# A transformer layer on eight cores: inputs laid out by partition, and a quad's last products set inside the next quad's first scores

## The chip, the cores and the metric

The kernel runs on the 8 cores of one Trainium2 chip, the same program on each with its own slice of the queries. Times are device microseconds of the slowest core. Engines are named PE (TensorE), DVE (VectorE), ACT (ScalarE), POOL (GpSimd) and SP (SyncE, which here issues every DMA).

## The reference, cut to what matters

```python
x = x + layernorm(attn(layernorm(x), Wq, Wkv, null_kv, Wout))
x = x + layernorm(ffn(layernorm(x), gate_w, w1, w2, w3, sw1, sw2, sw3))

# attn: 16 heads of 64, one shared key/value head, keys = values, causal
q   = (x @ Wq) * 64 ** -0.5
kv  = concat([null_kv, x @ Wkv])
out = softmax(causal(q @ kv.T)) @ kv @ Wout
# ffn: top 2 of 8 experts (softmax gate) of width 352, plus a shared expert of width 192
y   = sum_e comb[:, e] * ((silu(x @ w1[e]) * (x @ w3[e])) @ w2[e]) + shared(x)
```

x is (2, 1024, 128) in float32.

## The kernel before, in words

A batch entry has 1,024 tokens and is shared by four cores; each core owns every fourth token (256 queries, `x_own`) and reads all 1,024 as keys (`x_keys`, in an order of its own).

**Start.** SP loads the keys in three pieces (tiles 0 and 1, tiles 2 and 3, tiles 4 to 7; `KEYS_AT_A_TIME`, line 434), then the constants with the identity (`wide_f`), the query weights, masks and the rest, all down one queue. DVE takes statistics of the keys (line 1267), and only when those of all three pieces are issued does it compute scales (lines 1273, 1275) and normalize (line 1288; ACT does two of the eight tiles). Meanwhile PE multiplies a constant with itself (`keep_warm`, line 950). PE then transposes the eight tiles (line 960), makes keys and queries with weights split in a high and a low part (lines 965, 779), and POOL makes the low parts of the weights (line 476).

**Attention.** The heads go in four quads of four heads. A quad is cut in steps over tiles of keys: 6 steps in quads 0 and 3, 5 in quads 1 and 2. `score(s)` makes the scores of a step from a high and a low product (lines 837, 841) and adds masks (line 865); ACT takes exponentials (lines 662, 669); `weigh(s)` multiplies them with the values (lines 893, 900) into the one bank `o_ps`; POOL sums exponentials for the denominators (lines 419, 513). The maxima come a quad ahead: `maximum_unit` (line 794) makes rough scores in 14 units, DVE reduces them (lines 1188, 1192, 1199), PE turns them (`turn_maxima`, line 802), and DVE spreads them as rows of `q_hi` (`spread_rows`, line 1213). The low product of a quad's first step reads those rows. Units, next queries, turned maxima and denominators (`denominators`, line 808) share three banks in rotation (`misc`), in the order written in `FILL`: a bank is taken again only when its reader is done. `make` issues what `FILL` gives a step. PE's order is fixed by the loop at line 1022: for the last step of a quad the order is fill, the next quad's first score, this quad's last products.

**After attention** come the projection (line 941), two norms, the gate, the experts (lines 1098, 545, 728, 1111) and the end.

Of the kernel before, what the change touches and what calls it, by code (L numbers as in the profile page):

```python
# [15 lines left out]
P = 128  # L16
# [45 lines left out]
def sandwich_layer(nc, x_own, x_keys, wq, wide_f, wide_b, wout, w_up, sw2, w2, select, out):  # L62
# [5 lines left out]

    TOK, D = x_own.shape
    N = x_keys.shape[0]  # L70
    DH = 64
    HEADS = wq.shape[1] // DH
    QH = 4
    QUADS = HEADS // QH
    PAIRS = HEADS // 2
# [6 lines left out]
    SHID = sw2.shape[0]  # L82
    HID = w2.shape[0] // E
    K_SCALE = float(DH) ** -0.5
# [125 lines left out]
    with ExitStack() as ctx:  # L210
# [211 lines left out]
        @block.sync  # L422
        def _(sp):
            def move_queries(q):

                sp.wait_ge(q_high, 2 * (q + 1))
                if q >= 2:

                    sp.wait_ge(scores_ready, start[q - 1])
                sp.dma_start(q_hi[0:DH, q % 2, :].bitcast(F32), q_split[0:DH, q % QB, :].bitcast(F32)  # L430
                             ).then_inc(q_moved[q - 1], 16)

            for loaded, (t0, t1) in zip(keys_loaded, KEYS_AT_A_TIME):
                sp.dma_start(xk_sb[:, t0:t1, :], x_keys[t0 * P:t1 * P, :].rearrange("(t p) d -> p t d", p=P)
                             ).then_inc(loaded, 16)
            sp.dma_start(wide_sb[:], wide_f).then_inc(wide_loaded, 16)
            sp.dma_start(wq_raw[:, 0:QW], wq[:, 0:QW]).then_inc(wq_loaded, 16)
            sp.dma_start(wideb_sb[:], wide_b).then_inc(masks_loaded, 16)
            sp.dma_start(wq_raw[:, QW:], wq[:, QW:]).then_inc(wq_rest_loaded, 16)
            for c in range(NCHUNK):  # L440
                if c == 1:
                    sp.dma_start(x_sb[:], x_own.rearrange("(t p) d -> p t d", p=P)).then_inc(own_loaded, 16)
                    sp.dma_start(wout_sb[:], wout.rearrange("(p k) n -> k p n", k=P)).then_inc(wout_loaded, 16)
                    sp.dma_start(sel_raw, select.rearrange("e g n -> e (g n)")).then_inc(sel_loaded, 16)
                if c == NRAW:
                    for i in SHARED:
                        c0, rows, _ = PIECES[i]
                        sp.dma_start(down_w[0:rows, i, :], sw2[c0:c0 + rows, :]).then_inc(down_loaded, 16)
                    sp.dma_start(down_w[:, min(gated):max(gated) + 1, :], w2.rearrange("(i p) d -> p i d", p=P)
                                 ).then_inc(down_loaded, 16)  # L450
# [16 lines left out]
        def _(pool):  # L467
# [288 lines left out]
        def _(pe):  # L756
# [54 lines left out]

            def score(s):
                q, parts = steps[s]
# [177 lines left out]

# [15 lines left out]
            turn_maxima(0)  # L1007
            weigh(0)
            weigh(1)
# [12 lines left out]
            for s, (q, _) in enumerate(steps):  # L1022
                pos, last = place[s], s == start[q + 1] - 1
                if last:

                    make(q, pos, slice(None))
                if s + 1 < S and s + 1 >= BLOCK_STEPS:
                    score(s + 1)
                if not last:
                    make(q, pos, slice(0, 2))  # L1030
                for n in WEIGH_AT[pos] if 0 < q < QUADS - 1 else (pos,):
                    if BLOCK_STEPS <= start[q] + n < S - 1:
                        weigh(start[q] + n)
                if not last:
                    make(q, pos, slice(2, None))
# [118 lines left out]
        def _(dve):  # L1154
# [61 lines left out]

            def normalize(n, bank, cols, pairs, tokens, source, copied):

                small = slice(cols.start // 32, cols.stop // 32)
                dve.wait_ge(den_filled, n + 1)  # L1220
                dve.transpose(den_t[:, cols], bank[:, cols]).then_inc(den_turned, 1)
                dve.wait_ge(den_turned, n + 1)
# [10 lines left out]
                if n == 0:  # L1233
# [4 lines left out]
                                  ALU.mult).then_inc(o_done, 1)  # L1238

            def normalize_quad(q):  # L1240
                normalize(q, misc[:, use_no["den", q, 0] % MB, :], slice(0, HALF), slice(2 * q, 2 * q + 2),
                          slice(0, TOK), o_sb[:, q % 2, :], True)

            def normalize_block(t):
                half = slice(t * HALF // 2, (t + 1) * HALF // 2)
                normalize(QUADS - 1 + t, DEN_LAST, half, slice(PAIRS - 2, PAIRS), slice(t * P, (t + 1) * P),
                          O_BANKS[t][:, half], False)
# [62 lines left out]
            for q in range(QUADS - 1):  # L1310
# [7 lines left out]
                work = [use for pos, made in sorted(fill_of(q).items()) for use in made]  # L1318
                for use in [use for use in work if use[0] == ("den" if q else "q")]:

                    work.remove(use)
                    work.append(use)
                for kind, of, i in work:
# [9 lines left out]
                    elif kind == "den":  # L1333
                        normalize_quad(of)

# [20 lines left out]
            link(dve.tensor_scalar(take_mean[:], ident, -1.0 / D, None, ALU.add))  # L1356

            normalize_quad(QUADS - 2)
            for s in range(LQ + BLOCK_STEPS, S - 1):
# [142 lines left out]
```

## Time and profile before

| | |
|---|---|
| median of 3 runs | 127.59 us (127.52, 127.59, 129.07) |
| the profiled execution | 128.82 us, span of its slowest core 127.0 us |
| spans of the cores | 123.0 to 127.0 us |
| PE busy | 117.0 us (92%) |
| DVE, POOL, ACT busy | 91.0, 79.9, 77.6 us |

The profile is one execution, seen on its slowest core unless a row says otherwise. A row of a timeline gives its start, its duration, engine, line, operation, what it writes and reads, the number of instructions merged, and in brackets the idle time before it with what ended that. PE's durations overlap: what a matmul costs in a row of matmuls is the distance between starts. The chain of waits follows the last instruction back to what released it.

### The profile page before, as it was taken

What the parts mean: (1) busy time and instruction counts of PE and PEld (TensorE: products, weight loads), DVE (VectorE), ACT (ScalarE), POOL (GpSimd) and SP (SyncE); (2) the same over time, 40 slices, a digit from 0 to 9 for tenths busy, and PEclk for the clock granted to TensorE, in tenths of its full rate; (3) what the DMA queues carried; (4) which work ended last, traced back from release to release, by engine and by line L of the source; (5) the groups of instructions that cost most, each with busy time, mean ns of one, the idle gap of its engine ahead of it and who ended that gap; (6) DMA issues with size and microseconds to landing.
All of it is one profiled execution on the core that took longest, in us unless ns stands there. A gap on an engine that the chain in (4) does not pass through costs nothing.

```text
span 127.0 us, 2343 instructions; the slowest of 8 cores (123.0 to 127.0 us)
## 1 busy us (share of the span) xinstructions
PE 117.0 (92%) x788; PEld 83.9 (66%) x788; DVE 91.0 (72%) x251; ACT 77.6 (61%) x166; POOL 79.9 (63%) x82
## 2 busy tenths in 40 slices
PE   6995999899999999999999999999989999999960
PEld 2333656767775675546754665879489999988950
DVE  5528588576869868793838994786548488999923
ACT  4017894757559647236685426164859899965681
POOL 6003691097998899990999629149090699957800
PEclk9999997799999999999999999999999999999998
DMA  3899999728404070210000000000000000000001
GB/s 77 174 219 276 251 212 320 212 48 209 104 0 121 8 203 1 45 40 0 5 0 0 0 0 0 8 0 0 0 5 0 0 0 0 5 3 0 0 0 41
DMA packets 6703, 8.21 MB, mean 65 GB/s; under 512 B 412, under 2 KB 5596, under 8 KB 6692
## 3 DMA queue, kind: packets, MB, share of 16 engines
q1 hardware_dynamic: 6692, 8.07, 25.6%
q8 instruction: 6, 0.10, 0.3%
q14 instruction: 5, 0.04, 0.1%
HBM read 7.15 MB, written 0.13 MB: 57 GB/s over the span
## 4 chain that ended last, share of the span: by engine, by line
PE 60%; POOL 11%; DVE 9%; issue 7%; DMA 5%; ACT 4%; POOLq 1%; SPq 1%; DVEq 0%
PE o_ps L893 11%; POOL probs L545 11%; PE misc L794 9%; PE scores L841 8%; PE scores L837 7%; DMA xk_sb<-x_keys 5%; PE scores L1098 4%; PE misc L893 3%; PE misc L808 2%; DVE q_hi L1213 2%; PE misc L779 2%; PE scores L865 2%; PE misc L941 2%; DVE misc L1188 2%; PE scores L950 1%
## 5 line engine op out<-in xcount | busy, mean ns | idle before, releaser
L419 POOL TENSOR_TENSOR psums<-psums,probs 128x512 f32<-128x512 f32 (+6 forms) x27 | 29.9, 1108 | 9.8 <-ACT probs L669 3.5
L669 ACT ACTIVATE probs<-scores 128x512 f32<-128x512 f32 (+3 forms) x20 | 15.3, 768 | 14.7 <-PE scores L865 7.8
L545 POOL TENSOR_TENSOR probs<-probs,comb_wide 128x256 f32<-128x256 f32 x22 | 18.5, 873 | 6.6 <-ACT comb_wide L740 4.5
L1188 DVE CUSTOM_DVE_ANT_0 misc<-misc,wideb_sb 128x258 f32<-128x258 f32 (+2 forms) x32 | 14.6, 470 | 9.3 <-PE misc L794 9.2
L480 POOL TENSOR_TENSOR wu_lo<-wu_raw,wu_hi 128x752 fp32r<-128x752 f32 x8 | 14.3, 1787 | 4.4 <-ACT wu_hi L584 4.4
L837 PE MATMUL scores<-q_split,keys_both 128*128 128x512 f32 (+3 forms) x48 | 16.5, 376 | 0.0
L841 PE MATMUL scores<-q_hi,keys_both 128*128 128x512 f32 (+3 forms) x48 | 15.7, 368 | 0.7 <-DVE q_hi L1213 0.6
L1404 DVE TENSOR_TENSOR q_split<-probs,q_hi 128x256 fp32r<-128x256 f32 (+1 forms) x24 | 14.9, 643 | 1.2 <-ACT q_hi L728 1.2
L1192 DVE TENSOR_REDUCE m_part<-misc 128x1 f32<-128x384 f32 (+2 forms) x24 | 12.9, 552 | 1.0 <-PE misc L794 0.9
L794 PE MATMUL misc<-keys_both,q_split 128*128 128x258 f32 (+5 forms) x42 | 11.6, 362 | 0.6 <-DVE m_part L1188 0.6
L893 PE MATMUL o_ps<-probs,v_sb 128*64 128x256 f32 (+6 forms) x108 | 12.0, 352 | 0.0
L662 ACT ACTIVATE psums<-scores 128x512 f32<-128x512 f32 (+1 forms) x6 | 4.4, 740 | 11.6 <-PE scores L865 7.4
L728 ACT ACTIVATE q_hi<-probs 128x256 fp32r<-128x256 f32 (+1 forms) x24 | 9.6, 418 | 3.0 <-POOL probs L545 2.9
L841 PEld LDWEIGHTS scores<-q_hi,keys_both 128*128 128x128 f32 x48 | 9.4, 200 | 3.1 <-issue 1.6
L837 PEld LDWEIGHTS scores<-q_split,keys_both 128*128 128x128 f32 x48 | 9.1, 197 | 2.0 <-issue 0.8
L1098 PE MATMUL scores<-xo_hi,wu_hi 128*128 128x256 f32 (+1 forms) x46 | 9.6, 290 | 0.8 <-DVE probs L1398 0.4
L1398 DVE TENSOR_TENSOR probs<-xk_sb,scores 128x256 f32<-128x256 f32 (+1 forms) x23 | 9.2, 410 | 1.4 <-ACT xk_sb L717 1.4
L950 PE MATMUL misc<-key_scale 128*128 128x512 bf16 x27 | 9.1, 508 | 1.0 <-POOL eps_sb L469 1.0
L893 PEld LDWEIGHTS o_ps<-probs,v_sb 128*64 128x64 f32 x108 | 6.5, 136 | 4.7 <-issue 2.9
L794 PEld LDWEIGHTS misc<-keys_both,q_split 128*128 128x128 f32 x42 | 6.6, 189 | 4.3 <-issue 2.4
L717 ACT ACTIVATE xk_sb<-scores 128x256 f32<-128x256 f32 (+1 forms) x23 | 8.6, 381 | 1.1 <-DVE probs L1398 0.8
L1098 PE MATMUL scores<-xo_hi,wu_lo 128*128 128x256 f32 (+1 forms) x46 | 9.1, 279 | 0.0
(195 smaller groups left out, 261.8 us busy)
## 6 DMA issues: line engine op xcount, KB each, us to landing
wu_raw<-w_up SPq DMA_DIRECT2D x8, 376.0 KB, 6.7
q_hi<-q_split SPq DMA_DIRECT2D x3, 256.0 KB, 4.7
wout_sb<-wout SPq DMA_DIRECT2D x1, 512.0 KB, 10.5
heads_out<-select SPq DMA_DIRECT2D x1, 504.0 KB
psums<-wq SPq DMA_DIRECT2D x1, 384.0 KB, 7.6
xk_sb<-x_keys SPq DMA_DIRECT2D x2, 128.0 KB, 3.0
xk_sb<-x_keys SPq DMA_DIRECT2D x1, 256.0 KB, 6.8
wideb_sb<-wide_b SPq DMA_DIRECT2D x1, 168.5 KB, 6.5
```

Source lines behind the costliest of these rows:

```text
L419: eng.tensor_tensor(acc, acc, probs[:, step_no[s] % NPB, off:off + w], ALU.add).then_inc(summed, 1)
L480: pool.tensor_tensor(wu_lo[:, :, chunk(c)], wu_raw[:, c % NRAW, :, :], wu_hi[:, :, chunk(c)].bitcast(F32), ALU.subtract).then_inc(up_low, 1)
L545: pool.tensor_tensor(hidden[0:rows, i % NH, :], hidden[0:rows, i % NH, :], comb_wide[0:rows, gate, :], ALU.mult).then_inc(scaled, 1)
L669: done = act.activation(probs[:, step_no[s] % NPB, 0:total(parts) - first], step_cols(s)[:, first:total(parts)], ACT.Exp)
L794: mm = pe.matmul(bank[:, 0:n], queries_now[:, g * P:(g + 1) * P], k_hi[:, c0:c0 + n], start=True, stop=True)
L837: pe.matmul(dst, k_hi[:, kb * P:(kb + 1) * P], q_split[:, q % QB, cols], start=first, stop=False, skip_group_check=True)
L841: return pe.matmul(dst, k_lo[:, kb * P:(kb + 1) * P], q_hi[:, par, cols], start=False, stop=True, skip_group_check=True)
L893: mm = pe.matmul(bank[odd * DH:(odd + 1) * DH, dst], v_sb[:, kb, :], parity_of(src, odd), start=kb == 0 and (t0 == 0 or q == QUADS - 1), s ...
L1098: mm = pe.matmul(up_bank(i)[0:rows, m, :], weights[:, m, c0:c0 + rows], tokens[:], start=m == 0 and weights is wu_hi and tokens is xo_hi, ...
L1188: dve.tensor_tensor_reduce(out=bank, in0=bank, in1=maskn[:, 3 * P + 2 - n:], scale=1.0, scalar=LOWEST, op0=ALU.add, op1=ALU.max, accum_out ...
L1192: dve.tensor_reduce(part, bank, AX_X, ALU.max).then_inc(unit_max, 1)
L1404: dve.tensor_tensor(hidden_lo[0:rows, i % NHS, :], hidden[0:rows, i % NH, :], hidden_hi[0:rows, i % NHS, :].bitcast(F32), ALU.subtract).th ...
```

## The change: what it does

- **Layout.** `x_own`, `x_keys`, `wout` and `w2` are arranged on the host so that what one partition receives is contiguous in memory (keys: 1,024 bytes per partition in the first two pieces, 2,048 in the third, in place of runs of 512).
- **Warm-up.** 16 matmuls in place of 24; then 4 behind the arrival of the second piece of keys and 8 behind the third. One more of the same behind each of the units 4, 7 and 8 of quad 0.
- **POOL.** The low part of the key weights waits for all of DVE's normalized tiles, not for half of them.
- **Quad 0.** `weigh(0)` stands before the last maximum unit, not behind the second quad's queries.
- **Quad boundary.** What the last step of a quad makes (turned maxima) and its last products stand between the high and the low products of the next quad's first score.
- **Fill.** In quads 1 and 2 the denominators of the quad before move from step 3 to step 0, behind that step's products, with a fifth unit beside them; the turned maxima move from step 3 to step 4. DVE's work on the denominators is cut in two: it turns them at once and normalizes behind the quad's other work.

```diff
-    WARM = (24, 3, 3, 8)
-    FILL = {0: ["max"] * 4, 1: ["max"] * 4 + ["q"], 2: ["max"] * 5, 3: ["max", "den", "mt"], 4: []}
+    WARM = (16, 3, 3, 8)
+    WARM_LOADED, WARM_UNITS = (0, 4, 8), (4, 7, 8)
+    FILL = {0: ["max", "max", "den", "max", "max", "max"], 1: ["max"] * 3 + ["q"], 2: ["max"] * 5, 3: ["max"], 4: ["mt"]}
...
-                sp.dma_start(xk_sb[:, t0:t1, :], x_keys[t0 * P:t1 * P, :].rearrange("(t p) d -> p t d", p=P)
+                sp.dma_start(xk_sb[:, t0:t1, :], x_keys[:, t0 * D:t1 * D].rearrange("p (t d) -> p t d", d=D)
...
-            pool.wait_ge(norm_done, len(tiles_of("dve")) // 2)
+            pool.wait_ge(norm_done, len(tiles_of("dve")))
             low(1, wkv_lo[:], wkv_raw, wkv_hi[:])
-            pool.wait_ge(norm_done, len(tiles_of("dve")))
...
-            def score(s):
+            def score(s, meanwhile=None):
...
                     for part in made:
                         high(*part)
+                    if meanwhile:
+                        meanwhile()
                     if q == 0:
                         pe.wait_ge(kv_low, 1 if pos == 0 else 2)
...
             keep_warm(WARM[0], misc[:, MB - 1, :])
+            for loaded, n in zip(keys_loaded, WARM_LOADED):
+                pe.wait_ge(loaded, 16)
+                keep_warm(n, misc[:, MB - 1, :])
...
             for i in range(U):
+                if i == U - 1:
+                    weigh(0)
                 maximum_unit(0, i)
...
+                if i in WARM_UNITS:
+                    keep_warm(1, scores[:, 0, 1, :])
...
-                if last:
-
+
+                def weigh_steps():
+                    for n in WEIGH_AT[pos] if 0 < q < QUADS - 1 else (pos,):
+                        if BLOCK_STEPS <= start[q] + n < S - 1:
+                            weigh(start[q] + n)
+
+                def end_of_quad():
                     make(q, pos, slice(None))
-                if s + 1 < S and s + 1 >= BLOCK_STEPS:
-                    score(s + 1)
-                if not last:
+                    weigh_steps()
+
+                if last and s + 1 < S:
+                    score(s + 1, end_of_quad)
+                elif not last:
+                    if s + 1 >= BLOCK_STEPS:
+                        score(s + 1)
                     make(q, pos, slice(0, 2))
-                for n in WEIGH_AT[pos] if 0 < q < QUADS - 1 else (pos,):
-                    if BLOCK_STEPS <= start[q] + n < S - 1:
-                        weigh(start[q] + n)
-                if not last:
+                    weigh_steps()
                     make(q, pos, slice(2, None))
...
-                for use in [use for use in work if use[0] == ("den" if q else "q")]:
+                for use in [use for use in work if use[0] == "q" and q == 0]:
...
                     elif kind == "den":
-                        normalize_quad(of)
+                        turn_quad(of)
+                if q:
+                    normalize_quad(q - 1)
```

## Rows read from the trace of the kernel before

**Rows 1.** The page: the chain of waits of core 1, by line.
```profile
PE o_ps L893 11%; POOL probs L545 11%; PE misc L794 9%; PE scores L841 8%; PE scores L837 7%; DMA xk_sb<-x_keys 5%; PE scores L1098 4%; PE misc L893 3%; PE misc L808 2%; DVE q_hi L1213 2%; PE misc L779 2%; PE scores L865 2%; PE misc L941 2%
```

**Rows 2.** Spans of three of the cores, with the mean granted clock.
```profile
core 0: 123.1 us, clock 0.994
core 1: 127.0 us, clock 0.984
...
core 5: 123.3 us, clock 0.998
```

**Rows 3.** Timeline of core 1: third piece of keys, first key product, first weighing.
```profile
8.57 0.87 DVE L1267 BATCH_NORM_STATS2 stats<-xk_sb 128x6 f32<-128x128 f32 x4 [3.02 <-DMA xk_sb<-x_keys]
...
12.46 0.48 PE L965 MATMUL scores<-early,wkv_hi 128*128 128x512 f32 x1
...
26.27 0.65 PE L893 MATMUL o_ps<-psums,v_sb 128*64 128x256 f32 x4
```

**Rows 4.** The same of core 0, with DVE's shifts and POOL's first low part.
```profile
6.11 0.87 DVE L1267 BATCH_NORM_STATS2 stats<-xk_sb 128x6 f32<-128x128 f32 x4 [1.06 <-DMA xk_sb<-x_keys]
...
7.09 0.16 DVE L1275 SCALAR_TENSOR_TENSOR shift<-mv,rstd 128x4 f32<-128x4 f32 x1
...
8.37 0.46 POOL L476 TENSOR_TENSOR wkv_lo<-wide_sb,wkv_hi 128x128 fp32r<-128x128 f32 x1 [5.61 <-DVE xn L1288]
8.40 0.43 DVE L1275 SCALAR_TENSOR_TENSOR shift<-mv,rstd 128x4 f32<-128x4 f32 x1
...
9.99 0.47 PE L965 MATMUL scores<-early,wkv_hi 128*128 128x512 f32 x1
...
22.26 0.65 PE L893 MATMUL o_ps<-psums,v_sb 128*64 128x256 f32 x4
```

**Rows 5.** Timeline of core 5: warm-up, transposes, first key product.
```profile
3.08 6.11 PE L950 MATMUL misc<-key_scale 128*128 128x512 bf16 x19
...
9.03 1.04 PE L960 MATMUL scores<-wide_sb,xn 128*128 128x128 f32 x8
...
10.41 0.47 PE L965 MATMUL scores<-early,wkv_hi 128*128 128x512 f32 x1 [0.34 <-ACT early L570]
```

**Rows 6.** Chain of waits, core 1: eight warm-up matmuls late in the kernel.
```profile
90.41 1.73 PE scores L950 x8
```

**Rows 7.** Stretch of core 1: length, busy time (count) by engine, PEclk, DMA share, GB/s.
```profile
2.00:4.00 2.00, 2.00 (x7) 0.66 (x5) 1.67 (x9) 0.22 (x2) 0.75 (x1) 1.00 0.80 178
```

**Rows 8.** Stretch of core 1 with the clock down.
```profile
20.50:24.00 3.50, 3.50 (x15) 3.05 (x15) 1.94 (x6) 1.00 (x3) 0.21 (x1) 0.51 1.02 293
```

**Rows 9.** Stretches of core 3 before and after its clock fell.
```profile
8.00:11.00 3.00, 0.75 (x4) 0.48 (x4) 2.69 (x16) 1.39 (x5) 0.46 (x1) 1.00 0.95 264
11.00:14.50 3.50, 3.21 (x9) 2.34 (x10) 2.13 (x5) 2.49 (x6) 1.33 (x2) 0.51 0.97 242
```

**Rows 10.** Timeline, PE on core 1: boundary of quads 0 and 1, and a later unit.
```profile
37.72 0.39 PE L802 MATMUL misc<-wide_sb,m_all 128*8 128x128 f32 x2
38.03 0.73 PE L837 MATMUL scores<-q_split,keys_both 128*128 128x512 f32 x2
38.98 1.01 PE L841 MATMUL scores<-q_hi,keys_both 128*128 128x512 f32 x2 [0.21 <-DVE q_hi L1213]
39.83 0.23 PE L865 MATMUL scores<-wideb_sb 128*128 128x128 bf16 x1
...
45.79 0.44 PE L794 MATMUL misc<-keys_both,q_split 128*128 128x384 f32 x1 [0.29 <-DVE m_part L1188]
```

**Rows 11.** Timeline, DVE on core 1: boundaries of quads 0 and 1, and 1 and 2.
```profile
38.14 1.29 DVE L1213 TENSOR_TENSOR q_hi<-misc,wide_sb 8x512 fp32r<-8x512 f32 x2 [1.13 <-PE misc L802]
...
53.04 0.18 DVE L1199 TENSOR_REDUCE m_all<-m_part 128x8 f32<-128x24 f32 x1
...
55.11 0.72 DVE L1221 STREAM_TRANSPOSE den_t<-misc 128x512 f32<-128x512 f32 x1
```

**Rows 12.** Timeline, POOL on core 1: quad 0's sums are done.
```profile
41.25 0.26 POOL L513 TENSOR_TENSOR psums<-psums,probs_edge 8x32 f32<-8x32 f32 x1
```

More of the change, by code:

```diff
@@ L62, in sandwich_layer @@
 def sandwich_layer(nc, x_own, x_keys, wq, wide_f, wide_b, wout, w_up, sw2, w2, select, out):
-    TOK, D = x_own.shape
-    N = x_keys.shape[0]
+    TOK, D = out.shape
+    N = x_keys.shape[1] // D * P
     DH = 64
@@ L82, in sandwich_layer @@
     SHID = sw2.shape[0]
-    HID = w2.shape[0] // E
+    HID = w2.shape[1] // D * P // E
     K_SCALE = float(DH) ** -0.5
@@ L441, in _ @@
                 if c == 1:
-                    sp.dma_start(x_sb[:], x_own.rearrange("(t p) d -> p t d", p=P)).then_inc(own_loaded, 16)
-                    sp.dma_start(wout_sb[:], wout.rearrange("(p k) n -> k p n", k=P)).then_inc(wout_loaded, 16)
+                    sp.dma_start(x_sb[:], x_own.rearrange("p (t d) -> p t d", d=D)).then_inc(own_loaded, 16)
+                    sp.dma_start(wout_sb[:], wout.rearrange("k (p n) -> k p n", n=D)).then_inc(wout_loaded, 16)
                     sp.dma_start(sel_raw, select.rearrange("e g n -> e (g n)")).then_inc(sel_loaded, 16)
@@ L448, in _ @@
                         sp.dma_start(down_w[0:rows, i, :], sw2[c0:c0 + rows, :]).then_inc(down_loaded, 16)
-                    sp.dma_start(down_w[:, min(gated):max(gated) + 1, :], w2.rearrange("(i p) d -> p i d", p=P)
+                    sp.dma_start(down_w[:, min(gated):max(gated) + 1, :], w2.rearrange("p (i d) -> p i d", d=D)
                                  ).then_inc(down_loaded, 16)
@@ L1007, in _ @@
             turn_maxima(0)
-            weigh(0)
             weigh(1)
@@ L1215, in spread_rows, with turn_denominators, normalize @@
                                   ).then_inc(rows_ready, 1)
-            def normalize(n, bank, cols, pairs, tokens, source, copied):
-                small = slice(cols.start // 32, cols.stop // 32)
+            def turn_denominators(n, bank, cols):
                 dve.wait_ge(den_filled, n + 1)
                 dve.transpose(den_t[:, cols], bank[:, cols]).then_inc(den_turned, 1)
+            def normalize(n, cols, pairs, tokens, source, copied):
+                small = slice(cols.start // 32, cols.stop // 32)
                 dve.wait_ge(den_turned, n + 1)
@@ L1238, in normalize, with turn_quad @@
                                   ALU.mult).then_inc(o_done, 1)
+            def turn_quad(q):
+                turn_denominators(q, misc[:, use_no["den", q, 0] % MB, :], slice(0, HALF))
             def normalize_quad(q):
-                normalize(q, misc[:, use_no["den", q, 0] % MB, :], slice(0, HALF), slice(2 * q, 2 * q + 2),
-                          slice(0, TOK), o_sb[:, q % 2, :], True)
+                normalize(q, slice(0, HALF), slice(2 * q, 2 * q + 2), slice(0, TOK), o_sb[:, q % 2, :], True)
             def normalize_block(t):
                 half = slice(t * HALF // 2, (t + 1) * HALF // 2)
-                normalize(QUADS - 1 + t, DEN_LAST, half, slice(PAIRS - 2, PAIRS), slice(t * P, (t + 1) * P),
+                turn_denominators(QUADS - 1 + t, DEN_LAST, half)
+                normalize(QUADS - 1 + t, half, slice(PAIRS - 2, PAIRS), slice(t * P, (t + 1) * P),
                           O_BANKS[t][:, half], False)
@@ L1356, in _ @@
             link(dve.tensor_scalar(take_mean[:], ident, -1.0 / D, None, ALU.add))
+            turn_quad(QUADS - 2)
             normalize_quad(QUADS - 2)
@@ L1449, with rows_together @@
             select[half + owner, g, np.arange(P)] = 1
+    def rows_together(a):
+        return np.ascontiguousarray(a.reshape(-1, P, a.shape[1]).transpose(1, 0, 2).reshape(P, -1))
     same = {
         "wq": np.asarray(L0_attn_Wq),
-        "wide_f": None, "wide_b": None, "wout": np.asarray(L0_attn_Wout),
+        "wide_f": None, "wide_b": None, "wout": rows_together(np.asarray(L0_attn_Wout)),
         "w_up": np.ascontiguousarray(np.stack([side_by_side(L0_ffn_sw1, L0_ffn_w1),
                                                side_by_side(L0_ffn_sw3, L0_ffn_w3)], axis=1)),
-        "sw2": np.asarray(L0_ffn_sw2), "w2": np.asarray(L0_ffn_w2).reshape(E * HID, D), "select": select,
+        "sw2": np.asarray(L0_ffn_sw2), "w2": rows_together(np.asarray(L0_ffn_w2).reshape(E * HID, D)), "select": select,
     }
@@ L1486 @@
         in_maps.append({
-            "x_own": np.ascontiguousarray(x[b, c::per]), "x_keys": x[b, order], **same,
+            "x_own": rows_together(x[b, c::per]), "x_keys": rows_together(x[b, order]), **same,
             "wide_b": wide(spans_b, [(0, np.eye(P)), (0, mask_t), (0, mask_n), (0, mask_e)], bf16),
```

## The prediction

> **What bounds the kernel now.** I read first the page's chain of waits, to see which work sets the end: it runs mostly over PE's attention work (lines 893, 794, 841, 837), and 5% of it is the transfer of the keys [rows 1]. Second the spans of the cores, because the metric is the slowest one: core 1 took 127.0 us and core 0 123.1, for the same program [rows 2]. Third the timelines of single cores, to see where they part. On core 1 DVE idled 3.02 us for the third piece of keys and began its statistics at 8.57; the first key product stood at 12.46 [rows 3]. On core 0 the two stood at 6.11 and 9.99 [rows 4]. The distance is the same on both, 3.89 and 3.88 us: until then the arrival of the keys sets everything. On core 5 it did not. Its warm-up of 24 matmuls ended only at 9.19, its transposes began at 9.03 (ends are modelled) and its key product stood at 10.41, 1.38 us after [rows 5]. So a start is the later of "keys plus 3.9" and "end of warm-up plus 1.4".
>
> From the first key product to the end it is 123.1 - 9.99 = 113.1 us on core 0, 123.3 - 10.41 = 112.9 on core 5 and 127.0 - 12.46 = 114.5 on core 1 [rows 2 to 5]. Core 1's extra is the clock: its granted clock was 0.51 from 20.5 to 24.0 us [rows 8], that is PE at 1.2 instead of 2.4 GHz for nearly all of it. From key product to first weighing core 1 took 26.27 - 12.46 = 13.81 us and core 0 22.26 - 9.99 = 12.27 [rows 3, 4]: the fall cost 1.5 us.
>
> **The base.** The profiled execution took 128.82 us with a span of 127.0, so 1.8 lie around the span. It is 1.2 above the median of 127.59, whose slowest span was then about 125.8. I build the new slowest core from its parts and add 1.8, and do not carry core 1's late keys over to the median.
>
> **Layout.** It changes no byte count. Between 2 and 4 us, where runs of 512 bytes flow, the DMA engines moved 178 GB/s at a share of 0.80, so 222 at full share [rows 7]; between 20.5 and 24, where longer runs make up most, 293 at 1.02, so 287 [rows 8]. By these the 512 KB of keys need 1.8 us in place of 2.4. But core 1's keys came 2.5 us after core 0's with the same runs [rows 3, 4], and that spread is no matter of run length alone. Bounds: nothing, to all of core 1's lag and the 0.6, 3.1 us; I take 1.0 for the late cores, nearer the rate's 0.6 than the spread. The Trainium skill (DMA: Bandwidth & Descriptors, Specifications) gives 512 bytes as the smallest transfer for line rate, so by it the layout brings nothing; the first rival has that. The other loads laid out anew have their readers far behind: the first of them is read after 40 us, and if it were late only DVE's reductions for the projection would move. SP's queue keeps its order.
>
> **Warm-up.** 28 matmuls come ahead of the transposes in place of 24. With the clock up one costs 1.73 / 8 = 0.216 us [rows 6]. A core whose clock rises late, like core 5, is held until 9.03 + 4 x 0.216 = 9.9, and its key product moves from 10.41 to 11.3 [rows 5]. With the keys in by 7.5 us that is the latest core: keys at 7.5 give 11.4 by the 3.9, or 11.1 with the next item. So the slowest start goes from 12.46 in this profile (about 11.4 in a median run) to 11.3. The four and eight matmuls behind the arrivals fill the idle PE that core 3 shows: 0.75 us busy from 8 to 11, then clock 0.51 [rows 9]; the three single ones stand where PE waits for DVE's maxima and cost nothing on the path (0.65 if that cover were gone). I take it that the slowest core keeps its clock: -1.5 for cores like core 1, 0 for cores like core 5. The remainder is 112.9. Bounds: 112.9 to 114.5.
>
> **POOL.** On core 0 DVE's second shift took 0.43 us beside POOL's first low part, the first one 0.16 alone [rows 4]. Moved, it gives back 0.27 and then stands behind the normalization with 0.46, beside the transposes; PE and ACT wait for it at most 0.1. A gain of 0 to 0.3 where the keys bind, none where the warm-up binds. Taken: 0.
>
> **weigh(0) earlier.** It fills some 0.6 us in which PE waits for maxima. But ACT's exponentials of step 0 end only then, so the last unit, the second quad's queries, ACT's copies and DVE's low parts come later, and quad 1's first unit waits for those. Saved PE time is not on the path there; what is pushed is. Bounds -0.3 (the wait goes) to +0.35 (0.6 of products less the 0.25 in which DVE was busy anyway); taken +0.15, as both are near.
>
> **Quad boundary 0 to 1.** Before: turned maxima at 37.72 (0.31), high products from 38.03, low ones from 38.98, the second of which waits again for DVE, mask at 39.83 [rows 10]. Without waits high and low need 0.44 + 0.46, so PE idles 39.83 - 38.03 - 0.90 = 0.9, about 0.15 of it issue: 0.75. After: this quad's last products (0.8 us) lie in that gap, but the turned maxima now stand behind the high products, 0.44 later, and DVE's two rows of 1.29 us [rows 11] end 0.44 later. PE then still waits some 0.2. Gain 0.55.
>
> **Step 0 of quads 1 and 2.** The denominators (1.0 us of PE) now stand behind two units and the products, three units behind them. The sums are ready at 41.51 [rows 12], the new place is at about 42.9: no wait. But three banks rotate, and the fifth unit takes the bank of the denominators: PE waits until DVE has turned them, 0.72 us [rows 11] against two units of 0.2: about 0.45 lost, twice. In exchange the wait of the later unit (distance 0.4, 45.79 [rows 10]) goes, twice. Sum +0.1.
>
> **Boundaries 1 to 2 and 2 to 3.** The denominators were what PE did while DVE ended the maxima. At 1 to 2 the last maxima end at 53.2 [rows 11] and PE would now arrive at 52.7: 0.5 of waiting for the turned maxima, in place of the 0.9 between high and low products and 0.1 of issue ahead of the denominators: gain 0.5. At 2 to 3 wait and gain cancel. Then in step 0 of quad 3 the products wait for ACT's copy of `o_ps`, which now follows the exponentials: +0.15. DVE's later normalization has 3 us to its reader.
>
> **Sum.** -0.55 + 0.1 - 0.5 + 0.15 + 0.15 = -0.65. Span 11.3 + 112.9 - 0.65 = 123.5, and with 1.8 the time is 125.3 us, 1.8% under the median and 2.7% under the profiled execution.
>
> **The rivals.**
> - *The keys come no earlier* (0.15). For it speaks that core 0 and core 1 differ with equal runs. Slowest key product at 8.57 + 3.6 = 12.2, clock kept: 12.2 + 112.9 - 0.65 + 1.8 = 126.2.
> - *Every PE wait goes* (0.27): DVE has idle time in the quads and catches up; then boundaries give 0.75 + 0.65 + 0.4, the unit waits 0.8, no bank wait, no loss by weigh(0): 2.6 in place of 0.65 is 1.95 more, 123.35; with a third of it spent on new waits 124.0.
> - *The clock still falls on the slowest core* (0.1). The granted clock fell on core 3 after PE had done 0.75 us of work in 3 [rows 9]. If a core's 16 matmuls end early and its keys are late, PE idles between the parts, as before. One fall is 1.5: 126.8. The Trainium skill (TensorE: Matmul & The Clock Gate, What's actually happening) says that the array is throttled by default and activity releases it; the two falls in these rows, each behind work with gaps, agree.
> - *Slower than before* (0.04): PE's queue is in order, so denominators that come a few us earlier block three units, the next score and through it ACT. The place is step 0 of quad 1, the margin to POOL's sums 1.4 us [rows 12]. If POOL's chain ends 1.4 + 2.4 = 3.8 us late there (its low parts of the expert weights stand between the sums and need loads laid out anew), time is lost until 127.6 and more, say 128.5. Against it: POOL's chain is not touched itself.
> - *My forecast* has 0.44, its own range 124.5 to 126.0.
>
> **The numbers.** The range from 123.5 to 126.9 takes in all rivals but the last and the best case of the second. 2% is 2.55 us, about what a measurement of this kernel tells from no change: under 125.04 faster. The forecast is nearly on that line: 0.45 of its chance lies below (0.2), with the second rival's 0.27 that makes 0.47 faster. Slower than 130.1 is a part of the fourth, 0.03. The rest is 0.50.
>
> **What the profile after would show.** Spans of the cores lie closer together; the warm-up, not the keys, ends last ahead of the transposes on cores whose clock rises late; the third piece of keys lands by 7.5 on all. No core has a stretch at 0.5 before 24 us. Between high and low of each quad's first score stand lines 802 and 893 and a wait of under 0.3. The fifth unit of step 0 waits for line 1221, and at 1 to 2 line 802 waits for line 1199. Wrong it would be by keys still landing after 8, by a fall of the clock, or by step 0 without that wait.

## The result and the profile after

The kernel after took 127.25 us (median of 20 runs), the kernel before 128.03 on the same chip (20 runs): a ratio of 0.9952, 95% interval 0.9934 to 0.9970. It is 0.5% faster, which is within the 2% that count as no change. The forecast was 125.3 us with a range of 123.5 to 126.9; the time lies 0.35 above the range. One of the 20 runs after took 136.19 us, with four of its cores at a granted clock of 0.87; such slow runs are left out of every ratio, but not of the medians.

The profiled execution of the kernel after took 127.29 us. Its page (first row: the slowest core; then busy tenths of PE and the granted clock in 40 slices) and the spans of the cores:

```profile
span 125.5 us, 2356 instructions; the slowest of 8 cores (124.4 to 125.5 us)
...
PE   6998999979998889899998999999989999999960
...
PEclk9999999999999999999999999999999999999996
```

The spans lie within 1.1 us of each other, against 4.0 before [rows 2], and the clock row has no dip before the last slice. The start did what was forecast. Timeline of core 0, the slowest, at the start (start, duration, engine, line, operation, and in brackets the idle time before it and what ended that):

```profile
0.98 9.16 PE L952 MATMUL misc<-key_scale 128*128 128x512 bf16 x28 [0.98 <-POOL eps_sb L470]
...
6.18 0.87 DVE L1286 BATCH_NORM_STATS2 stats<-xk_sb 128x6 f32<-128x128 f32 x4 [1.14 <-DMA xk_sb<-x_keys]
...
11.36 0.47 PE L970 MATMUL scores<-early,wkv_hi 128*128 128x512 f32 x1 [0.34 <-ACT early L570]
```

The keys are there at 6.18 and would allow a key product at 10.1 (3.9 later, as in [rows 3, 4]). It stands at 11.36, because the 28 warm-up matmuls end only at 10.1: forecast 11.3.

The loss is behind that. From the first key product to the end core 0 took 113.1 us before and 125.5 - 11.36 = 114.1 after, both with the clock kept. All eight cores of the kernel after lie between 114.03 and 114.26. This distance, called the **remainder** below, repeats within 0.1 to 0.4 us over the cores of one kernel wherever the clock is kept, so it resolves terms that the time of a run does not. What PE waited for in it, by line (total, times, longest):

```profile
PE misc L802 <- DVE m_all L1213: 0.8, 2, 0.4
PE o_ps L895 <- ACT o_sb L601: 0.7, 3, 0.3
PE misc L794 <- DVE q_split L1191: 0.6, 1, 0.6
PE misc L794 <- DVE den_t L1233: 0.6, 2, 0.3
```

The first and fourth rows were forecast (PE ahead of the turned maxima, and ahead of the fifth unit). The second, PE waiting until ACT has copied `o_ps`, was forecast once, for quad 3, and comes three times. The third, 0.6 us once, is new and was not forecast. It belongs to `weigh(0)`. Timeline of core 0 after:

```profile
21.87 0.65 PE L895 MATMUL o_ps<-psums,v_sb 128*64 128x256 f32 x4 [0.23 <-ACT probs L669]
...
22.89 0.39 PE L794 MATMUL misc<-keys_both,q_hi 128*128 128x258 f32 x1
...
23.32 0.43 DVE L1202 CUSTOM_DVE_ANT_0 misc<-misc,wideb_sb 128x258 f32<-128x258 f32 x1 [0.79 <-PE misc L794]
...
24.49 0.69 DVE L1227 TENSOR_TENSOR q_hi<-misc,wide_sb 8x512 fp32r<-8x512 f32 x1 [0.48 <-PE misc L802]
...
25.21 1.41 DVE L1191 TENSOR_TENSOR q_split<-misc,q_split 64x512 fp32r<-64x512 f32 x2
...
26.67 0.49 PE L794 MATMUL misc<-keys_both,q_split 128*128 128x130 f32 x2 [0.65 <-DVE q_split L1191]
```

And the same places on core 0 before, the last unit and quad 1's first one:

```profile
20.50 0.35 PE L794 MATMUL misc<-keys_both,q_hi 128*128 128x258 f32 x1
...
21.20 0.42 DVE L1188 CUSTOM_DVE_ANT_0 misc<-misc,wideb_sb 128x258 f32<-128x258 f32 x1
...
24.55 0.68 PE L794 MATMUL misc<-keys_both,q_split 128*128 128x130 f32 x3
```

Count from the first key product (9.99 before, 11.36 after). The last unit moved from 10.51 to 11.53, by the 1.02 us that the products ahead of it take (they themselves first waited 0.23 for ACT's exponentials). DVE's reading of it moved from 11.21 to 11.96, the turned maxima and their rows with it, and the first unit of quad 1 from 14.56 to 15.31: +0.75. From the last unit of quad 0 to the first of quad 1 everything is one chain, PE, DVE, PE, DVE, PE, and `weigh(0)` stands ahead of its head.

The boundary of quads 0 and 1 on core 0 after:

```profile
35.81 0.73 PE L837 MATMUL scores<-q_split,keys_both 128*128 128x512 f32 x2
...
36.47 0.39 PE L802 MATMUL misc<-wide_sb,m_all 128*8 128x128 f32 x2
...
36.78 0.66 PE L895 MATMUL o_ps<-probs,v_sb 128*64 128x192 f32 x8
...
37.73 1.01 PE L841 MATMUL scores<-q_hi,keys_both 128*128 128x512 f32 x2
...
38.58 0.23 PE L867 MATMUL scores<-wideb_sb 128*128 128x128 bf16 x1
...
38.84 1.03 ACT L662 ACTIVATE psums<-scores 128x1024 f32<-128x1024 f32 x1 [0.93 <-PE scores L867]
...
39.76 0.59 ACT L601 ACTIVATE o_sb<-o_ps 128x512 f32<-128x512 f32 x1
...
40.50 1.08 PE L895 MATMUL o_ps<-psums,v_sb 128*64 128x512 f32 x4 [0.25 <-ACT o_sb L601]
...
43.24 0.39 PE L794 MATMUL misc<-keys_both,q_split 128*128 128x258 f32 x1 [0.31 <-DVE den_t L1233]
```

High products, turned maxima, last products, low products: the order of the diff, with no wait printed among them. What follows is new. ACT's exponentials begin 0.26 after the mask, as before, then ACT copies `o_ps`, and only then may PE overwrite it. That takes 1.77 us from the mask to the end of the copy. The same place on core 0 before, mask, last products and first weighing:

```profile
35.79 0.23 PE L865 MATMUL scores<-wideb_sb 128*128 128x128 bf16 x1
35.95 0.66 PE L893 MATMUL o_ps<-probs,v_sb 128*64 128x192 f32 x8
...
38.34 1.08 PE L893 MATMUL o_ps<-psums,v_sb 128*64 128x512 f32 x4
```

There the first weighing followed the mask by 2.55 us, with the last products between them, which covered ACT's 1.77. Now they are gone from there: it follows by 1.92, of which 0.25 is the wait for the copy. PE gets there 0.9 us sooner after the mask than before, and ACT's chain has lost its cover.

A table of the same starts on core 0, counted from the first key product:

| | before | after | difference |
|---|---|---|---|
| quad 1's first unit | 14.56 | 15.31 | +0.75 |
| first high product behind the boundary 0 to 1 | 26.77 | 27.25 | +0.48 |
| first weighing of quad 1 | 28.35 | 29.14 | +0.79 |
| first weighing of quad 2 | 44.87 | 45.77 | +0.90 |
| first weighing of quad 3 | 60.17 | 61.25 | +1.08 |
| end | 113.10 | 114.13 | +1.03 |

### The profile page after: what moved, and what is told of

Same layout as the page of the kernel before. It is cut to its first block, busy times and chain, and to the rows that moved or that the text cites. A ratio compares the mean times of both kernels' runs of the same rounds, so it can differ in the third digit from the quotient of the medians.

```text
span 125.5 us, 2356 instructions; the slowest of 8 cores (124.4 to 125.5 us)
## 1 busy us (share of the span) xinstructions
PE 115.3 (92%) x795; PEld 83.2 (66%) x795; DVE 92.1 (73%) x251; ACT 76.9 (61%) x166; POOL 80.2 (64%) x82
## 4 chain that ended last, share of the span: by engine, by line
PE 61%; POOL 12%; issue 9%; DVE 8%; ACT 7%; POOLq 1%; ACTq 0%; DVEq 0%
PE o_ps L895 12%; POOL probs L545 11%; PE misc L952 8%; PE misc L794 8%; PE scores L841 6%; PE scores L837 5%; PE scores L1112 4%; PE misc L895 3%; PE scores L952 2%; PE misc L943 2%; DVE m_part L1206 2%; DVE misc L1202 2%; PE misc L802 1%; PE misc L808 1%; ACT o_sb L601 1%
## 5 line engine op out<-in xcount | busy, mean ns | idle before, releaser
L837 PE MATMUL scores<-q_split,keys_both 128*128 128x512 f32 (+3 forms) x48 | 15.6, 357 | 0.0
L841 PE MATMUL scores<-q_hi,keys_both 128*128 128x512 f32 (+3 forms) x48 | 15.0, 354 | 0.1
L952 PE MATMUL misc<-key_scale 128*128 128x512 bf16 x31 | 10.0, 494 | 1.0 <-POOL eps_sb L470 1.0
L841 PEld LDWEIGHTS scores<-q_hi,keys_both 128*128 128x128 f32 x48 | 8.7, 188 | 1.4 <-DVE q_hi L1227 0.4
```

What stands on the lines that cost most here:

```text
L837: pe.matmul(dst, k_hi[:, kb * P:(kb + 1) * P], q_split[:, q % QB, cols], start=first, stop=False, skip_group_check=True)
L841: return pe.matmul(dst, k_lo[:, kb * P:(kb + 1) * P], q_hi[:, par, cols], start=False, stop=True, skip_group_check=True)
L952: pe.matmul(bank.rearrange("p (j n) -> p j n", j=CH // P), some, some.unsqueeze(1).broadcast_to([P, CH // P, P]), start=True, stop=True, s ...
```

## The experiments

All were timed in five rounds beside the kernel before on the same chip. Theory: the start does what was forecast; `weigh(0)` early, the new fill and the copies of `o_ps` together cost more than the boundaries gain. Rivals: the boundary order itself gains nothing, or the costs come about only together.

**The start alone.** The kernel before with the layout, the warm-up and POOL's edit.

> The kernel before with the first half of the change alone: layout, warm-up (16, then 4 and 8 behind the keys, and the three single matmuls) and POOL's later low part. Attention is as before. Theory: the start is what brings the gain and the attention half gives it back, about 1.1 us from the first key product to the end. Then this one is faster than the changed kernel: slowest key product at about 11.3 us, 113.0 from there to the end, 126.1 us in all, 1 us under the changed kernel (127.25). Rival: the three single warm-up matmuls or the layout lengthen what follows the start; then key product to end is 114 here too and the time 127.2.

125.90 us (ratio 0.980, 0.976 to 0.983), remainder 112.75 to 113.00 on all cores. The start group is worth about 2% by itself (1.7 to 2.4%). All the rest of the change costs 1.2 us of remainder.

**`weigh(0)` put back behind the queries**, else as after:

```diff
-                if i == U - 1:
-                    weigh(0)
                 maximum_unit(0, i)
...
             turn_maxima(0)
+            weigh(0)
             weigh(1)
```

> The changed kernel with weigh(0) where it was, behind the second quad's queries. Theory: weigh(0) ahead of the last unit delays the queries by 0.8 us (they start 11.8 us after the first key product, 11.0 before), and with them quad 1's first unit (15.3 after it, 14.6 before). Undone, quad 1's first unit stands 14.6 after the key product and the end is 0.7 earlier: 126.5 us. Rival: DVE's maxima, not PE's queries, set that unit; then it stays at 15.3 and the time at 127.2.

126.36 us (0.984, 0.980 to 0.987), remainder 113.20 to 113.46: it cost 0.8.

**The copy first**, else as after. ACT copies `o_ps` before it waits for the scores of a quad's first step:

```diff
                 pos, first = place[s], 0
+                if pos == 0 and q:
+                    act.wait_ge(av_done, s)
+                    take_heads(q - 1, o_ps[:], o_sb[:, (q - 1) % 2, :])
                 act.wait_ge(scores_ready, s + 1)
...
-                if pos == 0 and q:
-                    act.wait_ge(av_done, s)
-                    take_heads(q - 1, o_ps[:], o_sb[:, (q - 1) % 2, :])
```

> The changed kernel, but ACT copies a quad's finished products out of o_ps ahead of the first exponentials of the next quad, not behind them. Theory: the new order at the boundary makes PE wait 0.3 to 0.4 us in each of the quads 1, 2 and 3 for that copy ahead of the first weighing. Then these waits go and the time falls by 0.9 to 1.0: 126.3 us. Rival: the exponentials of the same step end last anyway, so the wait only changes its name; 127.2.

126.87 us (0.987, 0.984 to 0.991), remainder 113.55 to 113.79. The waits for the copy are gone, and the first weighing of quad 3 on core 0 is at 60.10, 1.15 us sooner than after. Then 0.6 is lost again in quad 3. Timeline of its core 0:

```profile
71.38 1.54 POOL L420 TENSOR_TENSOR psums<-psums,probs 128x384 f32<-128x384 f32 x2 [1.94 <-issue]
71.49 0.98 DVE L1377 TENSOR_SCALAR take_mean<-wide_sb 128x128 f32<-128x128 f32 x1
...
73.79 1.79 POOL L481 TENSOR_TENSOR wu_lo<-wu_raw,wu_hi 128x752 fp32r<-128x752 f32 x1
...
74.29 1.84 DVE L1253 TENSOR_TENSOR heads_out<-o_sb,inv 128x512 f32<-128x512 f32 x1
...
76.27 0.91 PE L943 MATMUL misc<-wout_sb,heads_out 128*128 128x128 f32 x6 [0.55 <-DVE heads_out L1253]
```

DVE's write of `heads_out` starts inside POOL's low part and ends 0.55 after it; where it does not meet one it takes 0.69 (below). The projection waits for it. The gain moved two engines onto each other.

**The fill of before**, else as after:

```diff
-    FILL = {0: ["max", "max", "den", "max", "max", "max"], 1: ["max"] * 3 + ["q"], 2: ["max"] * 5, 3: ["max"], 4: ["mt"]}
+    FILL = {0: ["max"] * 4, 1: ["max"] * 4 + ["q"], 2: ["max"] * 5, 3: ["max", "den", "mt"], 4: []}
...
-                for use in [use for use in work if use[0] == "q" and q == 0]:
+                for use in [use for use in work if use[0] == ("den" if q else "q")]:
```

> The changed kernel with the fill and DVE's order of before (denominators and turned maxima in step 3, four units in step 0), but with the last products still inside the next quad's first score. Theory: the fifth unit no longer waits for DVE to turn the denominators (0.35 us twice), and the denominators again cover the wait for the last maxima (0.5 us twice); against it the even filling is lost (0.1 and 0.5). Sum about -1.0: 126.3 us. Rival: the moved denominators were the useful part; then it is 0.5 slower, 127.8.

126.75 us (0.986, 0.983 to 0.990), remainder 113.53 to 113.68: the new fill cost 0.55 beside the new boundary order. DVE's work on the denominators stays cut in two here and in every run that has the new boundary order or the new fill, so that part was not tried by itself.

**The layout alone** and **the warm-up alone**, each on the kernel before.

> The kernel before with the layout of the inputs alone. Theory: the third piece of keys is there 0.5 to 1.5 us earlier on the late cores (by 7.1 us instead of up to 8.6), but PE's idle stretch ahead of the transposes is as before, so one clock fall (1.2 to 1.6 us) stays on most cores: first key product at 10.4 to 11.3, remainder 114.1 to 114.5 on cores with the fall, time 127.0, ratio 0.99. Rival: keys and clock are one matter, the fall goes with the late keys, and this alone gives nearly all of the start group's gain: no stretch at 0.5 before 24 us, 126.0. Second rival: 512-byte runs were no matter, and it is the warm-up that levels the start: keys as late as before, ratio 1.00.

Layout alone: 127.01 us (0.987, 0.984 to 0.989). All four arrays were laid out anew at once; the keys by themselves were not tried. The keys were there by 7.07 on all cores, and four of the eight kept the clock (remainder 112.91 to 113.10); the other four had a fall (114.51 to 114.70). Stretches of its core 0 (length, busy time and count of PE, PEld, DVE, ACT and POOL, PEclk, DMA share, GB/s):

```profile
17.00:20.50 3.50, 3.19 (x10) 2.25 (x10) 2.91 (x7) 1.53 (x5) 0.62 (x2) 0.69 1.11 390
20.50:24.00 3.50, 3.29 (x19) 2.54 (x17) 2.20 (x7) 2.66 (x5) 0.51 (x1) 0.82 0.50 192
```

> The kernel before with the new warm-up alone (16 matmuls, 4 behind the second piece of keys, 8 behind the third, three single ones among the maximum units). Theory: the clock is kept (no stretch at 0.5 before 24 us, remainder 112.8 to 113.0 on all cores), but the late cores' keys come up to 8.6 us as before, and their first key product stands at 12.2 to 12.5: time 127.0, ratio 0.99. Rival: the clock falls anyway where keys are late: remainder 114.2 or more on those cores, ratio 1.00. Second rival: the late keys themselves were a matter of the run and the warm-up alone gives the 126.0 of the start group.

Warm-up alone: 127.17 us (0.987, 0.985 to 0.990), remainder 112.81 to 113.14 on all cores, so no fall; but keys as late as before. Timeline of its core 4:

```profile
8.57 0.87 DVE L1273 BATCH_NORM_STATS2 stats<-xk_sb 128x6 f32<-128x128 f32 x4 [2.87 <-DMA xk_sb<-x_keys]
...
12.46 0.47 PE L969 MATMUL scores<-early,wkv_hi 128*128 128x512 f32 x1
```

So both theories held: the two halves of the start do different things, each is worth 1.3%, and together 2%. Over all traces, 128 cores with the new layout began on the third piece at 4.95 to 7.68 us, median 6.2, and one in 128 after 7.5. Of the 16 cores without it, 7 were after 7.5, median 7.0.

**The boundary order alone** on the new start (both edits of above undone):

> The kernel after with weigh(0) back behind the second quad's queries and the fill of before: start group, and a quad's last products inside the next quad's first score. Theory: weigh(0) early costs 0.8 us and the new step 0 about 0.55 from first key product to end; what is left are the three boundaries (worth about 0.8) against ACT's copies of o_ps ahead of a quad's first weighing (about 0.3 in each of quads 1 to 3). They cancel: 112.8 us from first key product to end (112.75 to 113.0 with the start group alone), time 125.8 us (125.7 to 126.1). If the two removed costs don't add up, since both are paid in the same slack: 113.2 and more, 126.3. Rival: the boundary order gains what was forecast for it and the copies are no cost, the loss lies in the other two edits alone: 112.0 and less, 125.1.

125.88 us (0.978, 0.976 to 0.980), remainder 112.65 to 112.83. The two removed costs add up: 114.15 - 0.8 - 0.55 = 112.8. Against the start group alone (112.9 in the middle) the boundary order gains only 0.15: PE still waits 0.7 in three times for ACT's copy.

**The same with the copy first:**

> The same kernel with ACT's copy of o_ps moved ahead of the exponentials of a quad's first step. Theory: the copies cost 0.3 us in each of quads 1 to 3; moved, quads 1 and 2 gain 0.3 each, while quad 3 gains nothing or loses 0.3, as DVE's heads_out then runs beside POOL's long operations: 112.2 us from first key product to end, time 125.2. Rival: the copy only changes places with the exponentials, and as much is lost at the scores' readers as is gained ahead of the weighing: 112.8 as without the move, 125.8.

125.05 us (0.971, 0.969 to 0.973), remainder 111.90 to 112.04: the copy's place was worth 0.8. Timeline of core 0, which answers to the boundary above:

```profile
34.71 0.66 PE L895 MATMUL o_ps<-probs,v_sb 128*64 128x192 f32 x8
...
35.85 0.60 ACT L601 ACTIVATE o_sb<-o_ps 128x512 f32<-128x512 f32 x1
...
36.50 0.23 PE L867 MATMUL scores<-wideb_sb 128*128 128x128 bf16 x1
...
36.77 1.03 ACT L665 ACTIVATE psums<-scores 128x1024 f32<-128x1024 f32 x1 [0.32 <-PE scores L867]
...
38.11 1.08 PE L895 MATMUL o_ps<-psums,v_sb 128*64 128x512 f32 x4
```

The copy lies in ACT's idle time ahead of the scores, and the first weighing follows the mask by 1.61 us in place of 1.92, with no wait. In quad 3 DVE and POOL met otherwise, and nothing was lost there (core 5):

```profile
72.97 0.69 DVE L1252 TENSOR_TENSOR heads_out<-o_sb,inv 128x512 f32<-128x512 f32 x1
73.00 1.25 POOL L420 TENSOR_TENSOR psums<-psums,probs 128x256 f32<-128x256 f32 x1 [0.17 <-PE o_ps L902]
```

**The copy first in the old boundary order**, on the new start alone:

> The start group alone, with ACT's copy of o_ps ahead of the exponentials of a quad's first step, and the order of the quad boundary as before. Theory: the copy first is worth something only with the new order, where a quad's last products stand ahead of the next score's end; in the old order those products stand behind that score, so ACT waits for them (about 0.8 us) ahead of its exponentials, and its idle time there is at most what the later weighing allows: 112.9 to 114.0 from first key product to end, no gain, likely 0.2 a quad lost: 126.4. Rival: the copy is a cost of the kernel in any order, 0.26 a quad: 112.1, 125.1.

126.51 us (0.989, 0.986 to 0.992), remainder 113.27 to 113.41: 0.4 lost. ACT now stands and waits for the last products of the quad (core 0):

```profile
37.30 0.60 ACT L601 ACTIVATE o_sb<-o_ps 128x512 f32<-128x512 f32 x1 [1.09 <-PE o_ps L900]
37.79 1.02 ACT L665 ACTIVATE psums<-scores 128x1024 f32<-128x1024 f32 x1
```

The copy's place is right or wrong only with respect to the place of the last products.

**`weigh(0)` early alone**, on the new start:

> The start group with weigh(0) ahead of the last maximum unit as the only other edit. Theory: its cost needs nothing of the rest of the change: PE's 1.0 us of products is on the path, as quad 1's first unit waits for DVE's low part of the queries whatever stands in the boundary. 113.7 from first key product to end (112.9 without), time 126.7. Rival: half of it is paid only together with the new boundary, where PE has no slack behind it: 113.2, 126.2.

126.90 us (0.984, 0.979 to 0.989), remainder 113.65 to 114.01: 0.9, as much alone as with the rest.

**The new fill alone**, on the new start and in the old order (this edit on the kernel with `weigh(0)` put back):

```diff
                 if last and s + 1 < S:
-                    score(s + 1, end_of_quad)
+                    make(q, pos, slice(None))
+                    score(s + 1)
+                    weigh_steps()
```

> The start group with the new fill of quads 1 and 2 (denominators and fifth unit in step 0, turned maxima in step 4, normalization cut in two), weigh(0) behind the queries and the boundary's old order. Theory: step 0 costs 0.1 to 0.2 and the boundaries 1 to 2 and 2 to 3 lose their cover, as denominators no longer stand ahead of the turned maxima while a quad's last products still stand behind the next score: PE waits for maxima and for rows of q_hi, 0.5 each: 114.0 from first key product to end, time 127.0. Rival: the fill costs the same 0.55 in either order, and the boundary order covers nothing of it: 113.4, 126.4. Second rival: the fill is a gain alone: 112.5.

129.04 us (1.001, 0.998 to 1.004), remainder 114.81 to 114.96, and 116.40 to 116.55 on three cores. The theory had the sign and too little of the size: 1.95 us on the cores that kept the clock, not 1.1. Timeline and one stretch of its core 0:

```profile
50.42 0.38 PE L802 MATMUL misc<-wide_sb,m_all 128*8 128x128 f32 x2 [0.84 <-DVE m_all L1214]
...
51.68 1.30 PE L841 MATMUL scores<-q_hi,keys_both 128*128 128x512 f32 x2 [0.21 <-DVE q_hi L1228]
```

```profile
53.00:56.00 3.00, 3.00 (x18) 1.51 (x17) 1.62 (x2) 1.02 (x1) 1.10 (x1) 0.57 0.00 0
```

Without the denominators ahead of them PE waits 0.84 for the maxima, then again for the rows, and behind these waits the clock fell in the middle of attention. The two edits belong together: the fill costs 1.95 in the old order and 0.55 in the new one, and the new order gains 0.15 with the old fill and 1.5 with the new one.

**The single matmuls left out** (`WARM_UNITS = ()`) on the new start:

> The start group alone (layout, warm-up, POOL), without the three single matmuls among the maximum units of quad 0. Theory: they cost nothing and are needed little; it is the 12 matmuls behind the arrivals that keep the clock: remainder 112.9 on all cores and 125.9 us as with them. Rival: they are what keeps the clock near 20 us, where units wait for DVE: a stretch at 0.5 to 0.8 between 17 and 24 us, remainder 114.2 or more on some cores, 127.0.

126.35 us (0.989, 0.985 to 0.992), remainder 112.87 to 112.93 on six cores, 114.46 and 114.54 on two. The rival holds for those two. Core 3:

```profile
17.00:20.50 3.50, 3.19 (x13) 2.62 (x13) 2.31 (x5) 0.93 (x5) 0.49 (x2) 0.64 1.06 381
```

They cost nothing measurable (112.9 with and without) and take away a fall that comes on some cores.

**Shorter warm-ups** on the version with the copy first, 12, 2 and 4 matmuls, and then 8, 2 and 2:

> The boundary order with the fill of before, weigh(0) back and the copy of o_ps first, with 12, 2 and 4 warm-up matmuls ahead of the transposes in place of 16, 4 and 8. Theory: on cores whose clock rises late the 28 matmuls and not the keys hold the transposes (first key product 11.3 with keys in by 5.5); ten fewer at 0.216 us take that hold away, and the slowest core is the one whose keys come last (7.1 to 7.7 us, product at 10.9 to 11.3). 0.2 to 0.4 us less than with 28, 124.7 to 124.9, remainder 112.0 on all cores. Rival: with PE idle between the parts the clock falls before 24 us on some cores: remainder 113.2 to 113.7 there, time 126.2.

> The same with 8, 2 and 2. Theory as with 12, 2 and 4: nothing more to gain, since the keys bind: 124.7, and the remainder tells how little work keeps the clock; if it falls before 24 us on cores with late keys, remainder 113.2 and more there and 126.2. Rival: fewer matmuls early let the clock rise later, so that the key products themselves run at 1.2 GHz: remainder more than 114 on some cores, 127.

With 18 in all 124.60 us (0.973, 0.969 to 0.977), remainder 111.80 to 112.00. With 12 in all it took 126.35 us (0.986, 0.982 to 0.990), remainder 112.33 to 114.11: seven cores had a mean clock of 0.97 to 0.98, against 0.988 and more on all with 18. Core 7:

```profile
5.00:8.00 3.00, 0.90 (x3) 0.11 (x2) 0.80 (x5) 0.63 (x3) 0.00 (x0) 1.00 1.00 266
8.00:11.00 3.00, 1.95 (x8) 1.39 (x8) 2.59 (x16) 2.33 (x8) 0.45 (x2) 0.58 0.95 230
11.00:14.50 3.50, 3.50 (x12) 2.85 (x12) 1.19 (x2) 1.93 (x3) 2.51 (x3) 0.50 1.05 282
```

The eighth, core 1, shows no fall and lost 1.2 us too (remainder 113.16). Its second and third products from the keys start 0.43 us apart (10.67 and 11.10), where on core 0 with 18 they start 0.24 apart (10.22 and 10.46): PE ran them at about half speed, as the rival had it.

28 against 18 on one chip:

> The new boundary order with the fill of before, weigh(0) back and the copy of o_ps first (28 warm-up matmuls ahead of the transposes), beside the same with 18 on one chip. 125.0, as in its first run: the hold of the warm-up sets the slowest core at 11.3.

> The same with 12, 2 and 4 matmuls, on the same chip. Theory: 0.3 to 0.5 less than with 28 (124.6), with keys the only thing that holds a core. Rival: the two are the same, since the slowest core's keys come as late (7.1 to 7.7) as the warm-up would have ended: within 0.15 of each other.

124.97 us (0.969, 0.964 to 0.974) with 28, 125.32 (0.970, 0.964 to 0.976) with 18. With 18 a core whose keys come early starts at 9.1 instead of 10 to 11, but now and then one loses its clock (one core at 113.19 here), and the slowest core sets the time. The rival holds: no difference that can be told, and 28 is the steadier choice. The version with the copy first is the best found: 2.9% and 3.1% under the kernel before in its two runs.

## Why the prediction was wrong

**The start: right, in mechanism and size.** Slowest first key product 11.36 (forecast 11.3), no fall of the clock before 24 us on any core, keys at 7.11 at the latest. The layout's 1.0 us for late cores: 8.57 in [rows 3] against 7.1 here and 7.7 at the latest in any trace with the new layout, so 0.9 to 1.5. The rule of the Trainium skill (DMA: Bandwidth & Descriptors, Specifications) that 512 bytes are enough for line rate would have made the layout worth nothing; here the measurement decides, ratio 0.987 for the layout alone, so that rule did not tell this case. The first rival, keys no earlier, fell with it, and the third, a fall of the clock, did not come about either. That activity releases the clock, as the Trainium skill says (TensorE: Matmul & The Clock Gate, What's actually happening), agrees with the kernels that leave matmuls out: no core fell in the start group, two of eight without the single matmuls, seven with 12 ahead of the transposes.

Of the 1.95 us between forecast and time 1.74 lie behind the start. Two terms make 1.5 of them: the copy of `o_ps` (0.87) and `weigh(0)` (0.62); the first boundary adds 0.28.

**`weigh(0)` earlier: wrong, and beyond its own bounds.** Forecast +0.15 with bounds of -0.3 and +0.35; measured +0.75 in the trace, 0.8 by undoing it and 0.9 by doing it alone. The prediction said that it fills 0.6 us in which PE waits for maxima. But the last unit reads no maxima, and stood at 20.50, directly behind the others. The 1.02 us went ahead of the head of a chain through DVE and back, of which only 0.27 was slack. "Saved PE time is not on the path there" was true of where the products came from and was not asked of where they went.

**The copy of `o_ps`: the largest miss. Forecast once, +0.15; measured three times, 1.02 in sum (0.31, 0.30 and 0.41 by the starts), 0.8 by moving it.** The step saw the wait in quad 3 alone. It costed the moved products by the hole that they fill, and did not ask what they had covered where they stood: ACT's exponentials and copy.

**Boundaries: the mechanism right, half the size at the first.** 0 to 1 gained 0.27, not 0.55: the 0.75 us of idle time before is filled, but 0.95 us of products and edge products stand in it. 1 to 2 gained 0.43 (0.5 forecast), 2 to 3 0.11 (0).

**Step 0 of quads 1 and 2: the sum right, one part not.** The fifth unit waits for DVE's turning with a printed idle time of 0.31, which costs 0.36 and 0.34 (0.45 forecast). Forecast to come back was 0.4 twice. In quad 2 it was 0.48; in quad 1 only 0.11, as PE there waits 0.36 ahead of the next queries (line 779, for DVE's reduction) in place of the unit's wait. The sum is +0.1 as forecast, by two deviations that cancel. That the old fill is 0.55 better all the same lies at the boundaries 1 to 2 and 2 to 3: the denominators there cover the maxima, for which PE now waits 0.38 twice. The forecast had the first of these waits in its gain of 0.5, and did not ask what the new order would gain with the old fill.

Measured +0.77 - 0.27 + 1.02 + 0.11 - 0.43 - 0.11 = +1.09 (core 0 before against core 2 after, in the order `weigh(0)`, boundary 0 to 1, copies, step 0, boundaries 1 to 2 and 2 to 3), where the forecast had -0.65. The 1.74 between them and 125.3 make 127.04, against 127.25.

**The rivals and the signs.** Of the rivals, that every wait of PE goes (0.27) was the furthest off: waits changed places, and none of its extra gain came. POOL's chain was never late. All signs named under what the profile would show came true, and the time was still 1.5% above the forecast: none of them looked at the two terms that failed.

## What to carry to other kernels

Cost a moved piece of work twice: by the hole that it fills, and by what it covered where it stood, on every other engine. Ahead of a piece that heads a chain through another engine, even work that must be done anyway costs nearly its whole length. And look at pairs of edits: here one was worth 0.15 us or 1.5, and the other cost 0.55 or 1.95, by whether its partner was there, and one moved copy gained 0.8 in one order and lost 0.4 in the other.

## What the runs showed of the hardware

- Some operations of DVE and POOL take longer beside each other. `heads_out` takes 0.69 us where it starts first, and 1.84 where it starts inside POOL's low part, ending 0.55 after it. `take_mean` takes 0.23 alone and 0.98 beside POOL's sums. In the other direction POOL's sum took 1.25 us beside DVE's `heads_out` in the version with the copy first, and 0.74 for the same shape where that did not run. The Trainium skill (VectorE: DVE Perf Modes, Two Vector instructions with no wait between them) has Vector's second SBUF read interface as shared with GpSimd; that `heads_out` has two SBUF inputs agrees. That this is the cause of the longer times was not tried.
- The clock falls in the middle of attention too, behind waits of 0.84 and 0.21 us, and only on three of eight cores in one profile (0.57 from 53 to 56 us, 1.6 us of remainder). The same instructions on another core keep it.
- The time from first key product to end was the same within 0.4 us on the eight cores of a run, and on two chips (111.90 to 112.04 and 111.84 to 111.95 for the version with the copy first), where PE ran at its higher level from the first key product on. A term of some 0.3 us, lost in the spread of run times, can be read from it.
